# Loops over blocks and tiles written out, and each tile's store issued one tile later

### Which function is being tuned?

```python
def favor_features(data, proj):
    dn = data / math.sqrt(hd)
    norm_sq = 0.5 * jnp.sum(dn * dn, axis=-1, keepdims=True)
    comb = jnp.einsum('bhnd,md->bhnm', dn, proj) - norm_sq
    comb = comb - jnp.max(comb, axis=-1, keepdims=True)
    return jnp.exp(comb) / math.sqrt(m) + EPS

def attn(x):
    q, k, v = heads(x @ qkv_w.T + qkv_b)
    q_p, k_p = favor_features(q, pm), favor_features(k, pm)
    kv = jnp.einsum('bhnm,bhnv->bhmv', k_p, v)
    out = jnp.einsum('bhnm,bhmv->bhnv', q_p, kv)
    normalizer = jnp.einsum('bhnm,bhm->bhn', q_p, jnp.sum(k_p, axis=2))
    return (out / (normalizer[..., None] + EPS)) @ proj_w.T + proj_b

def ffn(x):
    probs = softmax(x @ Wg)                       # 8 experts
    mask, scores = top_2(probs)                   # scores sum to 1
    h = relu(einsum('ebsd,edh->ebsh', x * mask, W1) + b1)     # 128 -> 256
    y = einsum('ebsh,ehd->ebsd', h, W2) + b2                  # 256 -> 128
    return sum(y * scores)

xn = layernorm(x)
return x + attn(xn) + ffn(xn)
```

### Which lines change?

The helpers that drive the engines over blocks and tiles no longer make a loop on the engine: every block and every tile is written out, with constant numbers. Experts and rows are still looked up from the table, once in four tiles. On the sync engine a tile's body now issues the load four tiles ahead and then the store of the tile before, in place of its own; the last tile's store follows at the end. The sync engine's own loops over input and output blocks stay.

```diff
         def over_blocks(eng, body, ahead, first=1, by=PER):
 
-            for n in range(first):
-                body(block_at(n))
-            rounds = (NBLK - first - ahead) // by
-            with eng.Fori(0, rounds) as i:
-                for n in range(first, first + by):
-                    body(Block(by * i + n, n % PER, by // PER * i + n // PER, n % NQ, by // NQ * i + n // NQ))
-            for n in range(first + by * rounds, NBLK):
+            for n in range(NBLK):
                 body(block_at(n))
...
         def over_tiles(eng, body, ahead, look_up):
-            groups = (TILES - ahead) // NX
-
             def group(n, tiles):
                 for j, found in zip(tiles, look_up(n, len(tiles))):
                     body(j, *found)
 
-            group(0, [tile(n) for n in range(NX)])
-            with eng.Fori(1, groups) as g:
-                group(NX * g, [Tile(NX * g + i, g, i) for i in range(NX)])
-            group(NX * groups, [tile(n) for n in range(NX * groups, TILES)])
+            for first in range(0, TILES, NX):
+                group(first, [tile(n) for n in range(first, min(first + NX, TILES))])
...
+            def store_tile(j):
+                sp.wait_ge(y_kept, j.n + 1)
+                sp.dma_start(rows(y_rows, TR * j.n), y_tile[:, j.i]).then_inc(y_stored[j.i], 16)
+
             def tile_body(j, row_ahead):
                 if later(j, NX):
                     load_tile(later(j, NX), row_ahead)
-                sp.wait_ge(y_kept, j.n + 1)
-                sp.dma_start(rows(y_rows, TR * j.n), y_tile[:, j.i]).then_inc(y_stored[j.i], 16)
+                if j.n:
+                    store_tile(tile(j.n - 1))
...
             over_tiles(sp, tile_body, NX, rows_ahead)
+            store_tile(tile(TILES - 1))
```

### What does the profiler show before the change?

One profiled execution on the slowest core, in us unless ns is written; L12 is line 12 of the kernel. 1 busy time (PEld: TensorE's weight loads), 2 busy tenths in 40 slices (PEclk: granted clock), 3 DMA queues, 4 the chain that ended last, 5 costly groups with the idle time before them and its releaser, 6 DMA issues.

```text
span 645.9 us, 15440 instructions
## 1 busy us (share of the span) xinstructions
PE 526.5 (82%) x4784; PEld 301.2 (47%) x4785; DVE 468.6 (73%) x1347; ACT 317.1 (49%) x534; POOL 270.9 (42%) x309
## 2 busy tenths in 40 slices
PE   2888888878888765699999989988888888888894
PEld 1333343333334321377888888843333343333342
DVE  6898898977889784375666656656777777777774
ACT  2455555544555551233444434445665665665662
POOL 1176766764666670000000000045555545665554
PEclk9999999988999975599999999998999999999999
DMA  8312111211111122034444444431233222332232
GB/s 254 108 60 74 61 55 55 74 59 40 59 61 35 46 74 78 10 83 125 128 124 124 126 130 128 116 94 38 75 98 81 72 70 66 85 94 73 73 96 70
DMA packets 79599, 54.41 MB, mean 84 GB/s; under 512 B 8896, under 2 KB 74944, under 8 KB 79296
## 3 DMA queue, kind: packets, MB, share of 16 engines
q1 hardware_dynamic: 69264, 36.04, 19.5%
q0 software_dynamic: 8192, 16.79, 8.9%
q10 hardware_dynamic: 2096, 0.99, 0.5%
HBM read 29.94 MB, written 23.86 MB: 83 GB/s over the span
## 4 chain that ended last, share of the span: by engine, by line
PE 50%; DVE 22%; issue 9%; ACT 8%; DMA 5%; SPq 3%; POOL 2%; DVEq 1%; ACTq 0%; POOLq 0%
PE bank L1410 6%; PE pair L1170 5%; DMA x_tile<-x_rows 5%; PE pair L1295 5%; PE pair L1160 5%; PE bank L1306 4%; DVE mx L728 4%; PE bank L1269 3%; DVE mx L972 3%; PE bank L1141 3%; PE pair L1183 3%; PE bank L1194 3%; ACT part_hi L574 2%; DVE stack L967 2%; PE pair L1391 2%
## 5 line engine op out<-in xcount | busy, mean ns | idle before, releaser
L427 POOL DMA_INDIRECT x_rows<-xn,slot x128 | 126.6, 989 | 37.0 <-issue 37.0
L461 POOL DMA_INDIRECT v_space<-y_rows,slot x128 | 121.9, 952 | 43.3 <-issue 41.8
L972 DVE TENSOR_REDUCE mx<-pair 128x16 f32<-128x1024 f32 x64 | 78.2, 1222 | 33.6 <-PE pair L1160 33.3
L585 ACT ACTIVATE e_space<-pair 128x1024 f32<-128x1024 f32 x64 | 65.5, 1024 | 75.3 <-PE pair L1295 75.2
L448 POOL COPY slot<-y_slots 128x8 uint32<-128x8 uint32 (+1 forms) x16 | 3.0, 188 | 226.2 <-DMA y_rows<-y_tile 181.6
L728 DVE TENSOR_REDUCE mx<-pair 128x16 f32<-128x1024 f32 x64 | 78.1, 1220 | 26.3 <-PE pair L1170 26.3
L504 ACT ACTIVATE e_space<-pair 128x1024 f32<-128x1024 f32 x64 | 65.6, 1025 | 32.2 <-PE pair L1183 32.2
L1410 PE MATMUL bank<-w_sb,hid 128*128 x568 | 77.8, 281 | 0.0
L1410 PEld LDWEIGHTS bank<-w_sb,hid 128*128 128x128 f32 x568 | 69.8, 193 | 3.3 <-issue 0.2
L639 ACT ACTIVATE xt_hi<-pair 128x256 f16<-128x256 f32 x71 | 27.2, 383 | 82.3 <-PE pair L1391 82.3
L1160 PE MATMUL pair<-feat_hi,stack 64*128 64x256 f16 x256 | 34.3, 288 | 32.2 <-DVE stack L967 25.9
(11 more groups left out here) (153 smaller groups left out, 1098.4 us busy)
## 6 DMA issues: line engine op xcount, KB each, us to landing
x_tile<-x_rows SPq DMA_DIRECT2D x71, 128.0 KB, 2.2
y_rows<-y_tile SPq DMA_DIRECT2D x71, 128.0 KB, 1.9
xb<-in_x SPq DMA_DIRECT2D x16, 256.0 KB, 2.8
x_back<-in_x SPq DMA_DIRECT2D x16, 256.0 KB, 3.6
out<-res SPq DMA_DIRECT2D x16, 256.0 KB, 2.6
w_sb<-in_w SPq DMA_DIRECT2D x2, 1024.0 KB, 6.4
x_rows<-xn,slot POOLq DMA_INDIRECT x128, 2.2
v_space<-y_rows,slot POOLq DMA_INDIRECT x128
```

Of the source, the lines that this page charges most:

```text
L427: pool.indirect_dma_start(x_rows[:, :], bass.IndirectOffsetOnAxis(ap=slot[:, b.q, r * BT + t:r * BT + t + 1], axis=0), xn[:, b.q, t], None ...
L461: pool.indirect_dma_start(y_got[:, b.k, n], None, y_rows[:, :], bass.IndirectOffsetOnAxis(ap=slot[:, b.q, n:n + 1], axis=0)).then_inc(gath ...
L585: nc.scalar.activation(e_query[:, b.k, i], fm[:, :], ACT.Exp).then_inc(qs_free, 1)
L972: nc.vector.tensor_reduce(out=mx[:, t], in_=tm[:, :].rearrange("p (h m) -> p h m", h=H), axis=AX.X, op=ALU.max, negate=True).then_inc(qmx_ ...
```

### How fast was the old version?

| what | value |
|---|---|
| time, median of 3 runs | 646.56 us |
| profiled execution | 647.7 us, span 645.9 us |
| TensorE busy | 526.5 us (82%) |
| VectorE busy | 468.6 us (73%) |
| ScalarE busy | 317.1 us (49%) |
| GpSimd busy | 270.9 us (42%) |
| chain that ended last | TensorE 50%, VectorE 22%, issue 9%, ScalarE 8%, DMA 5% |
| from one block to the next, first stage | 12.8 to 13.9 us, once 18.54 us |
| from one block to the next, third stage | 13.72 to 13.88 us, its first and last few apart |
| TensorE busy, DMA share, 300 to 400 us (tile stage) | 91.6 us of 100, 0.45 |
| granted TensorE clock, 136 to 155 us; 155 to 169 us | 0.73; 1.00 |

### What was predicted before the run?

The prediction took the sync engine's load and store order in the tile stage and loop turns as what costs time; 17 + 5 + 1 = 23 us off 646.6 gives 623.6, predicted as 623.5 us, range 616 to 633.

### Faster or slower?

The edit saved 3.7% of the run time.

The changed kernel took 621.97 us, the median of 4 runs (619.03 to 624.47), against 646.59 us (643.03 to 647.49) for the kernel before on the same chip: a ratio of 0.963, 95% interval 0.9585 to 0.9675. The profiled execution took 624.47 us, its span is 622.7 us. Some executions of one kernel show a lower granted clock and take 1.5 to 2% longer than the fastest; times here are medians of all executions, ratios are formed without those.

The account below looks back on a forecast made before the run.

Parts of the forecast that it names:

- main cause: Tile stage: the sync engine loads only after waiting for and storing the previous result; a store one tile later removes TensorE's 0.64 us wait.
- tile term: Tile stage: TensorE sets the pace, about 7.3 us a group, 1.0 us less, over 17 groups 17 us.
- step on the look-up: Tile stage: TensorE's own look-up of experts stays, 0.2 us a group beside 4 x 1.77 us.
- block term: Block stages: about 5 us from the first stage's one loop turn, 1 us for the rest of both stages.
- rival: Straight code fetched for every engine stalls TensorE four or five times, 5 us each, no store gain: 665 us; slower 0.03.

### Why was the prediction right, and what in it was not?

The forecast was 623.5 us (616 to 633), faster; the measured time is 621.97 us.

**The main cause was right.** Of the 23.2 us between the two profiled spans 18.7 are the tile stage's. The forecast said that the sync engine's order, a load only after the wait for the result of the tile before and after its store, held TensorE in the tile stage, and that one tile of lead would remove it. With the store put one tile later alone, and every loop kept, the 71 tiles took 128.6 us against 145.3, 16.6 of the 18.7 us that the whole change gained there, and the kernel's ratio was 0.962 where the whole change had 0.963 and, measured again, 0.954. With everything written out and the store in its old place the tiles took 138.8 us, 6.5 less than before, and TensorE waited for loads almost as long as ever (10.7 us of its weight loads' time against 11.7). With the stores issued by GpSimd, each for its own tile, the wait was gone too and the tiles took 132.3 us. It is the wait ahead of the load that cost, and not the traffic of a store beside a load: in the changed kernel a store still goes out 0.46 us behind its result and the next load often 0.56 us behind the store.

The Trainium skill, page "Perfetto Trace Analysis", section "DMA Optimizations", suggests giving loads and stores to different engines where there are loops or control flow. The run with GpSimd's stores agrees: 13.0 us less in the tile stage. Issuing the store later on the same engine gave 16.6.

**The tile term, 17 us, measured 18.7, and its step on the look-up failed.** The forecast kept 0.2 us a group for TensorE's look-up of experts (4 x 1.77 + 0.2 = 7.3 us). The look-ups are still in the changed kernel, and its groups take 7.07 us, 1.77 us for each tile. With the loops kept and the store later a group takes 7.24 us. So the 0.2 us belonged to the loops and not to the look-up as such, and writing out removes them: 128.6 to 126.6 us, 2.1 us in all. Which engine's loop it is was not tried.

**The block term, 5 + 1 us, measured 4.5 us in all outside the tiles.** Its parts are larger. From the second block to the last the first stage fell from 191.56 to 184.78 us, 6.8 us, and with VectorE's blocks written out alone it was 184.96: the forecast left open whose turn it is, and it is VectorE's. The forecast compared the long block of 18.54 us with neighbours of "12.8 to 13.9" us, which measure 12.75 to 13.80; written-out blocks alternate between 12.73 and 13.67 us, and this one is of the short kind, so 5.8 us were lost in it. But not all of that is the turn's. In the kernels that kept the loop (store later; sync engine's tiles; stores by GpSimd) the same block took 16.20, 16.22 and 16.37 us. So the turn costs about 3.5 us, and 2.3 us of the profile before were added in that execution. A lower clock is in both numbers: from 142 to 150 us the granted clock was 0.50 in the kernel before, 0.79 in the three others, and 1.00 with VectorE's blocks written out. The remaining 1.0 us of the 6.8 are blocks in the loop that take up to 0.16 us longer than written-out ones, and in the third stage they come to 0.6 us more (151.58 against 150.97 us for the same eleven blocks). The forecast held that looped and written-out blocks have the same period and took 1 us for both stages without a row for it; the rows give 1.6.

The Trainium skill, page "Runtime: NRT & Kernel Launch", section "Instruction fetch mechanics", says that code comes in blocks of 16 KiB in sequence, and that a taken branch to a target outside the two blocks held costs a fetch. The traces agree in part. One queue for instructions moved 24 packets and 0.39 MB before and 41 packets and 0.67 MB after, about 16 KB each. The packets at the long turn of VectorE's block loop, which stopped VectorE for 2.4 us, are of the other queue and of about 8 KB (23 packets, 0.19 MB in all). In the short tile loop no packet of instructions moved from 300 to 400 us, and written out a group of four tiles is only 0.17 us shorter.

**What was not foreseen took 4.5 us back.** The first block took 15.93 us in place of 13.55 (2.4 us), and the way from the last tile to the third stage 26.14 in place of 24.06 (2.1 us). In that second stretch the granted clock was 0.87 against 0.95, and over the kernels it orders the times: 1.00 with 23.4 us, 0.95 with 24.1, 0.87 with 26.1, 0.81 with 27.4, 0.77 with 29.4. The last of these is a kernel in which only the sync engine's tiles were written out, so the fall can come without the change. But all three profiles with everything written out had it, at 0.87, 0.81 and, with the changed kernel measured again, 0.77, and of the five others only that one was below 0.95; whether writing out makes it likelier stays open. The third stage and the stretch ahead of the tiles gained 1.1 and 1.0 us, of which 0.6 are the change's by the rows above: the stretch ahead of the tiles took 56.2 us in some kernels that keep their loops and 57.2 in others. That the total came out within 2 us of the forecast is in part luck: 18.7 + 6.8 + 1.0 + 1.1 - 2.4 - 2.1 = 23.1 us, against 17 + 5 + 1 = 23.

**The rival did not come.** The forecast's strongest rival was that straight code has to be fetched for every engine and that TensorE stalls for it. It was priced at 5 us for each of four or five stalls, and at 665 us in all; added to 646.6 that is 667 to 672 us, and 665 comes out only with five stalls and the block stages' 6 us kept. Code was fetched in the tile stage: from 300 to 400 us no packet of instructions moved before, and 17 after. But on its way the written-out tile stage left 1.77 us only for three results, 1.91, 2.35 and 2.10 us apart, about 1 us together. The longest came with one load that took 4.20 us to land; what delayed it was not tried.

### What carries over to other kernels?

When one engine issues both the loads ahead and the stores behind, follow the circle from a result through store, load and first use to the next result, and compare it with the compute of the tiles that it spans: 5.41 us against 5.31 for three tiles had no slack, and one tile more gave it 1.66 us, with the same four buffers for results. Putting the load ahead of the wait for the result is a change of a few lines, does not make the store later, and carried 16.6 us of the 23; writing everything out is worth looking at for long loop bodies, where one turn cost 3.5 us, and gives little for short ones, 0.17 us for each group of four tiles. A stall once removed should be priced by several executions, since the clock behind it fell to 0.50 in one and to 0.79 in three others.

### What did the runs show of the hardware?

- The granted clock behind one and the same stall differed between executions: from 142 to 150 us it was 0.50 in the kernel before, where TensorE had stood idle for 2.14 us, and 0.79 with the store later, where it had stood idle for 1.94 us. The block at that place took 18.54 and 16.20 us.
- VectorE stood still for 2.6 to 2.9 us where its long loop turned back, and packets of instructions were brought in meanwhile; with that loop written out neither is there. The short tile loop turned without any such packet, and 17 packets in 100 us of written-out tile stage left the pace of 1.77 us a tile.
- The first block took 15.93, 15.98, 16.09 and 15.99 us in the four profiles whose VectorE had its first stage written out, and 13.55, 12.59, 12.60 and 12.59 us in the four that kept that loop. Up to 16 us the starts agree to within 0.15 us; what differs is the duration of TensorE's matmuls of one shape. Kernel before, and below it the changed kernel:

```profile
21.49 0.66 PE L1136 MATMUL bank<-ident_sb,xn 128*128 128x128 f32 x4
22.77 0.39 PE L1170 MATMUL pair<-key_hi,stack 64*128 64x512 f16 x2 [0.63 <-ACT e_space L504]
```

```profile
21.51 1.11 PE L1131 MATMUL bank<-ident_sb,xn 128*128 128x128 f32 x4
...
22.79 0.61 PE L1165 MATMUL pair<-key_hi,stack 64*128 64x512 f16 x2 [0.17 <-ACT e_space L499]
```

  They run at about half the pace until about 28.5 us; in the kernel before they do so until about 21.5 us, and in the three others with the loop until about 16 us. The windows show a granted clock of 1.00 for all of this, so the rows do not name the cause, and why the form of VectorE's code should matter stays open. It costs 3.3 to 3.5 us against the shortest, beside the 4.4 us that writing out gains in the rest of that stage over the kernel with the store later (189.16 to 184.78).
